# A nine-chunk RWKV and mixture-of-experts kernel: last chunk split, filler matmuls, packed column vectors, Newton's rsqrt and new instruction orders

## The chip, the cores and the metric

The kernel runs on one core of a Trainium2 chip. The metric is the device time of one execution in microseconds (us), the median of several runs. The engines are PE (TensorE, matrix multiplications and transposes), DVE (VectorE), ACT (ScalarE), POOL (GpSimd) and SP (SyncE, which here only starts DMAs). Each engine works through its own list of instructions in order, and they meet at semaphores.

## The reference, cut to what matters

The input x is [2, 2048, 128]: 4096 tokens of 128 channels. First comes an RWKV block (time mixing, then channel mixing), then a layer norm, then a mixture of 8 experts with one expert for each token, then a last layer norm.

```python
h = _layer_norm(x, ln1_g, ln1_b); hp = _shift(h)
xk, xv, xr = (h * m + hp * (1.0 - m) for m in (mix_k, mix_v, mix_r))
k = xk @ w_tk; v = xv @ w_tv; r = sigmoid(xr @ w_tr)
y = _wkv(time_decay, time_first, k, v)          # a recurrence over the 2048 tokens of a sequence
x = x + r * y
h2 = _layer_norm(x, ln2_g, ln2_b); hp2 = _shift(h2)
kk = square(relu(ck @ w_ck)); x = x + sigmoid(cr @ w_cr) * (kk @ w_cv)
x = _layernorm(x0 + x)
gates = softmax(x @ wg); idx = argmax(gates)     # first 512 tokens of an expert are kept
out = _layernorm(x + gate * (gelu(x_e @ w1[e] + b1[e]) @ w2[e] + b2[e]))   # dropped tokens: _layernorm(x)
```

## The kernel before

**Mixing loop.** The tokens are cut into chunks of four tiles of 128 tokens, `CHUNK_TILES` = [[4, 4, 4, 4], [4, 4, 4, 4]], one row for each sequence, so eight chunks, 0 to 7. A chunk goes through some thirty stages, and each engine has a list written out by hand in `ORDER` (lines 28 to 62): `zs:6` is stage `zs` of chunk 6. `run` walks the list. Nothing is reordered at run time, so an engine that waits in one stage holds back all the stages behind it. The stages that the text needs, in the order in which a chunk meets them:

- `ln1`, `ln1m` on DVE: statistics of x, then mean and variance (L654, L660). `ln1m` on POOL (function `norm`): the reciprocal root by a power (L348, L349), then the normalized rows `xn` (L367). `ln1m` on PE: transposes; on ACT: `hT`.
- `kmm`, `vmm`, `rmm` on PE (L1009, L1010): the three projections. `m1`, `s`, `aa` on DVE are the scans of the recurrence (L706, L730, L761), with `m2`, `m3`, `d1`, `d2`, `bv`, `df`, `yq`, `yy`, `ry` around them, and Exp, Ln and Tanh on ACT.
- `x1` on DVE adds the result; `x1s`, `x1m` are the second layer norm, with its `x2n` on POOL, and `xx` on POOL keeps x plus x1.
- `ck` and `kk1` on PE are the four matmuls of the hidden layer (L1061), `cr` the gate, `cv` the product with `w_cv` (L1085). `p2`, `zz`, `zs`, `zm` on DVE, `zm` on POOL (the root) and `x3` on DVE (L870) make the rows that go to the experts; `x3` on PE and ACT transposes them.
- Routing: `lg` on PE (L1098), `r0`, `r1`, `rc`, `ri`, `oh` on DVE, `oh` on PE (ranks, L1109 to L1113), `r2`, `r3`, `r4` on DVE, the last of which writes `sidx` (L931). `r4` on POOL (function `scatter`, L413) starts an indirect DMA for each tile into the dispatch tensor in HBM.

**Vectors at the start.** Eleven vectors of 128 values and the 32 rows of `b1` are loaded as 43 rows by 12 small DMAs into `vrows`; PE transposes them (L1000) after 16 warming matmuls (L998), DVE copies the result to `vcol` and makes eight scaled weight tiles `wm_sb` from it (function `vectors`, called in `ln1m:0`).

**Between the loop and the experts.** A token that finds its expert full keeps its row, scaled by a second root, `dsc`. POOL computes `dsc` for chunks 0 to 6 in one piece after `scatter(5)` (L421 to L424, 28 columns), and for chunk 7 at its end. ACT scales all 32 row tiles (`drop_rows`, L619), ahead of `x_hi(0)` (L629), the first copy that the experts need. PE runs 11 filler matmuls of 512 columns behind its list (L1124, two records each). SP waits for all scatters, then loads the dispatched rows of the eight experts. The split of `w1` into two parts is done by ACT (L586) behind the last hidden stage and by DVE (L824) in `p2:7` and `x3:7`.

**Experts.** For each expert PE transposes, multiplies three times by the split `w1` (L1162 to L1164), then by `w2` (L1139). Work is counted in nine units, the last expert being two of two tiles each. DVE adds bias and gate and takes statistics (`gated`), POOL computes the root (`e_rstd`), DVE normalizes (`finish`), and POOL sends each tile by an indirect DMA (`send`, L449). On POOL the two last roots stand ahead of the second half of unit 6.

## Time and profile before

| quantity | value |
|---|---|
| median of 3 runs | 274.74 us (273.81 to 275.28) |
| the profiled execution | 274.25 us |
| its span, first to last instruction | 272.5 us |
| PE / DVE / ACT / POOL busy | 217.9 / 192.3 / 162.1 / 190.5 us |
| mean granted clock of TensorE | 0.926 of full speed |

The profile comes from one execution, whose own time is 1.75 us above its span and 0.5 us below the median. "Busy" is time in which an engine executes; an engine can be idle since it waits for a semaphore or since its own sequencer is issuing. The granted clock is given as a share of 2.4 GHz. A timeline row gives the start, the time, the engine and line, the operation, the output and input tiles, and in brackets the idle time of the engine ahead of it with what ended it. TensorE records come in pairs for one fp32 matmul, since each is executed in two passes.

### The profile page before, as it was taken

How to read it: one execution, taken by the hardware profiler on the slowest of the kernel's cores; microseconds unless marked ns; L12 is line 12 of the kernel's file. 1: busy time of each engine (PE TensorE's matmuls, PEld its weight loads, DVE VectorE, ACT ScalarE, POOL GpSimd, SP SyncE). 2: the span in 40 equal slices, each digit the busy share in tenths (PEclk: the TensorE clock that was granted, in tenths of full speed). 3: DMA queues.
4: the chain of work that ended last, by engine and by line, in shares of the span. 5: the costliest groups of instructions: out<-in, count | busy, mean ns of one | idle time of the engine just before them, and what ended most of it. 6: DMA issues, size and time to landing. Idle time of an engine off the chain costs nothing.

```text
span 272.5 us, 4151 instructions
## 1 busy us (share of the span) xinstructions
PE 217.9 (80%) x1215; PEld 157.4 (58%) x1215; DVE 192.3 (71%) x674; ACT 162.1 (59%) x275; POOL 190.5 (70%) x256
## 2 busy tenths in 40 slices
...
PEclk9979959999999999999999999757999999999855
...
GB/s 114 266 171 265 233 0 2 2 0 1 2 0 0 0 2 11 29 22 21 2 126 301 32 45 23 9 13 29 174 322 136 19 38 37 33 40 29 21 48 9
DMA packets 26956, 17.92 MB, mean 66 GB/s; under 512 B 2242, under 2 KB 24833, under 8 KB 26934
## 3 DMA queue, kind: packets, MB, share of 16 engines
...
q0 software_dynamic: 2048, 3.67, 3.9%
q8 instruction: 10, 0.16, 0.2%
...
q10 hardware_dynamic: 60, 0.02, 0.0%
...
## 4 chain that ended last, share of the span: by engine, by line
POOL 42%; PE 32%; issue 11%; DVE 9%; ACT 2%; POOLq 0%; DVEq 0%
POOL rs L349 8%; POOL xn L367 7%; POOL x2n L367 6%; PE ps_cv L1139 5%; POOL disp L413 5%; PE ps_h L1124 4%; PE ps_cr L1139 4%; POOL lnw L348 3%; POOL x_raw L394 3%; POOL out_dram L449 3%; POOL nmr L361 2%; PE ps_h L998 2%; POOL nmr L359 2%; POOL dsc L424 2%; PE ps_ta L1004 1%
## 5 line engine op out<-in xcount | busy, mean ns | idle before, releaser
L413 POOL DMA_INDIRECT disp<-rows,sidx x32 | 35.6, 1113 | 13.6 <-issue 8.2
L349 POOL TENSOR_TENSOR rs<-lnw,mhalf 128x4 f32<-128x4 f32 (+1 forms) x33 | 35.0, 1060 | 2.7
L1061 PE MATMUL ps_h<-cx,wck_sb 128*128 128x512 f32 x64 | 30.7, 603 | 0.1
L1085 PE MATMUL ps_cv<-wcv_sb,kk 128*128 128x128 f32 x256 | 30.1, 276 | 0.0
L1085 PEld LDWEIGHTS ps_cv<-wcv_sb,kk 128*128 128x128 f32 x256 | 29.2, 192 | 0.1
L639 ACT ACTIVATE kk<-ps_h,vcol 128x512 f32<-128x512 f32 x16 | 11.0, 689 | 26.5 <-PE ps_h L1164 26.3
L367 POOL TENSOR_SCALAR xn<-x_raw,rs,nmr 128x128 f32<-128x128 f32 x32 | 24.3, 773 | 0.9
L348 POOL TENSOR_SCALAR lnw<-mv 128x4 f32<-128x4 f32 (+1 forms) x33 | 10.7, 324 | 20.3 <-DVE mv L660 18.4
L576 ACT ACTIVATE kk<-ps_h 128x512 f32<-128x512 f32 x32 | 18.5, 594 | 7.9 <-PE ps_h L1061 7.4
L449 POOL DMA_INDIRECT out_dram<-xn,tid x18 | 18.3, 1014 | 6.8 <-issue 3.2
L359 POOL TENSOR_SCALAR nmr<-mv 128x4 f32<-128x4 f32 x16 | 6.0, 377 | 20.9 <-DVE mv L660 20.9
L367 POOL TENSOR_SCALAR x2n<-x,rs,nmr 128x128 f32<-128x128 f32 x32 | 20.0, 636 | 0.9
L1009 PE MATMUL ps_vr<-hT,wm_sb 128*128 128x512 f32 x32 | 18.1, 651 | 1.6 <-ACT THR L531 1.5
L1010 PE MATMUL ps_vr<-hT,wm_sb 128*128 128x512 f32 x32 | 18.1, 650 | 0.0
L579 ACT ACTIVATE kk<-kk 128x1024 f32<-128x1024 f32 x16 | 16.9, 1058 | 0.5
L1139 PEld LDWEIGHTS ps_cv<-w_sb,kk 128*128 128x128 f32 x144 | 16.7, 192 | 0.8 <-ACT kk L639 0.5
L1061 PEld LDWEIGHTS ps_h<-cx,wck_sb 128*128 128x128 f32 x64 | 11.1, 190 | 10.3 <-issue 9.3
L1139 PE MATMUL ps_cv<-w_sb,kk 128*128 128x128 f32 x144 | 17.0, 276 | 0.1
L449 POOL DMA_INDIRECT out_dram<-x2n,tid x14 | 14.0, 1000 | 3.9 <-issue 3.0
L654 DVE BATCH_NORM_STATS2 st<-z 128x6 f32<-128x128 f32 x64 | 14.0, 279 | 0.3
L1139 PEld LDWEIGHTS ps_cr<-w_sb,kk 128*128 128x128 f32 x112 | 13.0, 192 | 1.5 <-ACT kk L639 1.2
L1139 PE MATMUL ps_cr<-w_sb,kk 128*128 128x128 f32 x112 | 13.3, 276 | 0.8 <-ACT kk L639 0.8
...
## 6 DMA issues: line engine op xcount, KB each, us to landing
...
disp<-rows,sidx POOLq DMA_INDIRECT x32, 2.3
```

Source lines behind the costliest of these rows:

```text
L348: link(g.tensor_scalar(w, var, 1.0, LN_EPS, ALU.mult, ALU.add))
L349: last = g.tensor_tensor(dst, w, mhalf[:, 0:w.shape[1]], ALU.pow)
L367: last = g.tensor_scalar(dst(j), src(j), rs[:, k, p, j:j + 1], nmr[:, k, p, 1, j:j + 1], ALU.mult, ALU.add)
L413: g.indirect_dma_start(out=disp[:, :], out_offset=bass.IndirectOffsetOnAxis(ap=sidx[p][:, j:j + 1], axis=0), in_=rows[:, t0[c] + j, :], in ...
L449: g.indirect_dma_start(out=out_rows, out_offset=bass.IndirectOffsetOnAxis(ap=tid[:, e, j0 + j:j0 + j + 1], axis=0), in_=eo[u % NEO][:, j, ...
L576: a.activation(kk[p][:, f, 0:ntok[c]], ps_h[f % 2][:, 0:ntok[c]], ACT.Relu).then_inc(s("relu"), 1)
L579: a.activation(both, both, ACT.Square).then_inc(s("kka"), 1)
L1009: t_.matmul(dst[:, 0:ntok[c]], wm_sb[:, r, 0, :], hT[c % 2][:, 1:ntok[c] + 1], start=True, stop=False)
L1010: t_.matmul(dst[:, 0:ntok[c]], wm_sb[:, r, 1, :], hT[c % 2][:, 0:ntok[c]], start=False, stop=True)\
L1061: t_.matmul(ps_h[f % 2][:, 0:ntok[c]], wck_sb[:, f * P:(f + 1) * P], cx[c % 2][:, 0:ntok[c]], start=True, stop=True).then_inc(s("hmm"), 1)
L1085: last = t_.matmul(ps_cv[:, j * C:(j + 1) * C], kk[p][:, f, j * TILE:(j + 1) * TILE], wcv_sb[:, f, :], start=(f == 0), stop=(f == FB - 1))
L1139: last = t_.matmul([ps_cv, ps_cr][u % 2][:, j * C:(j + 1) * C], kk[p][:, f, t], w2_sb[:, e, f, :], start=(f == 0), stop=(f == FB - 1))
```

## The change

- The last chunk of the second sequence becomes two chunks of two tiles: nine chunks, 0 to 8, and 7 and 8 are half as long. Half-size instructions take their place, and everything that is done once for each chunk is done nine times.
- The host stacks the eleven vectors and `b1` as columns of one array and the four small weight matrices in another (layout only). One DMA loads `vcol`, one loads `wt_sb`. The 12 small DMAs, the transpose and the copy are gone. Scaled weights 0 and 1 are made ahead of the rows of chunk 0, the other six behind them. The rows `xn` of chunk 0 are normalized on DVE; POOL makes the root only.
- A PE stage `hot:g` issues `HOT[g]` filler matmuls (identity by identity, 128 columns): 6 at each of six places among the first stages, ahead of `ck:0`, and 16 at two places near the end, `hot:6` and `hot:7`. From `hot:6` on they wait for all ReLUs of the last chunk. The 11 long fillers stay.
- POOL no longer computes `dsc`. DVE does behind its list, for all 32 tiles at once, with three small instructions and a reciprocal root by integer estimate and three Newton steps (11 instructions, each waiting for the one before). ACT scales the 28 tiles of chunks 0 to 6, DVE the four of chunks 7 and 8.
- The roots of expert units 6, 7 and 8 are computed by DVE in the same way (12 instructions each, directly behind the statistics). POOL's list then holds only the sends. Units 7 and 8 are each finished before the next is begun.
- The split of `w1` becomes a stage of its own, `wh` on ACT and `wl` on DVE, one expert at a time, spread over the end of the list.
- All four orders are rewritten.

```diff
-CHUNK_TILES = [[4, 4, 4, 4], [4, 4, 4, 4]]
+CHUNK_TILES = [[4, 4, 4, 4], [4, 4, 4, 2, 2]]
+X1_ON = "DPPPPPPPP"
+DROP_ON_DVE = 2
+OWN_RSTD = 3
+HOT = [6, 6, 6, 6, 6, 6, 16, 16]
+HOT_EARLY = 6
 ORDER = dict(
+    dve="""ln1:0 ln1m:0 n1:0 ln1:1 ln1m:1 m1:0 m2:0 m3:0 ln1:2 ln1m:2 n1:1 s:0 ln1:3 m1:1 ln1m:3 m2:1 d1:0 m3:1
+    d2:0 ln1:4 x2d:0 ln1:5 s:1 bv:0 aa:0 ln1m:4 df:0 yq:0 d1:1 yy:0 m1:2 ry:0 m2:2 d2:1 x1:0 m3:2 n1:2
+    bv:1 n1:3 x1s:0 ln1m:5 x1m:0 aa:1 s:2 ln1:6 n1:4 x2d:1 df:1 m1:3 yq:1 yy:1 d1:2 ry:1 ck:0 d2:2 x1:1
...
+    zz:4 r0:3 r1:3 df:8 yq:8 x1:7 yy:8 x1s:7 ck:6 wl:0 rc:3 p2:5 x1m:7 ry:8 ri:3 oh:3 zs:4 zz:5 zm:4
+    r2:3 zs:5 x1:8 x1s:8 x1m:8 ck:7 x3:4 wl:1 r3:3 zm:5 p2:6 zz:6 wl:2 r4:3 wl:3 x3:5 zs:6 r0:4 zm:6
+    r1:4 rc:4 ri:4 oh:4 ck:8 p2:7 r2:4 r3:4 r4:4 zz:7 r0:5 zs:7 zm:7 r1:5 rc:5 ri:5 x3:6 oh:5 r2:5 r3:5
+    r4:5 wl:4 r0:6 x3:7 r1:6 rc:6 ri:6 oh:6 r2:6 r3:6 p2:8 zz:8 r4:6 zs:8 r0:7 r1:7 zm:8 rc:7 ri:7 wl:5
+    wl:6 oh:7 r2:7 r3:7 x3:8 r4:7 r0:8 r1:8 wl:7 x2d:8 rc:8 ri:8 oh:8 r2:8 wl:8 r3:8 r4:8""",
+    pe="""ln1m:0 kmm:0 vmm:0 ln1m:1 hot:0 kmm:1 rmm:0 hot:1 vmm:1 ln1m:2 hot:2 rmm:1 kmm:2 vmm:2 ry:0 ln1m:3
+    rmm:2 hot:3 kmm:3 hot:4 vmm:3 x1m:0 hot:5 ln1m:4 ry:1 rmm:3 ck:0 kmm:4 kk1:0 cr:0 x1m:1 cv:0 ln1m:5
...
+    vmm:7 lg:2 ry:5 cv:3 x1m:4 oh:2 rmm:7 cr:3 ck:4 cr:4 vmm:8 x1m:5 ry:6 kk1:4 cr:5 ck:5 rmm:8 kk1:5
+    x3:3 cv:4 x1m:6 ry:7 lg:3 cv:5 ck:6 ry:8 oh:3 kk1:6 x1m:7 cr:6 cv:6 ck:7 x3:4 cr:7 kk1:7 lg:4 x1m:8
+    x3:5 cv:7 oh:4 ck:8 cr:8 kk1:8 lg:5 hot:6 x3:6 oh:5 lg:6 cv:8 oh:6 x3:7 lg:7 hot:7 oh:7 hot:8 x3:8
+    lg:8 oh:8""",
...
+    pool="""ln1m:0 ln1m:1 ln1m:2 ln1m:3 ln1m:4 xx:0 x1m:0 ln1m:5 x1m:1 zm:0 ln1m:6 xx:1 ln1m:7 x1m:2 ln1m:8 xx:2
+    zm:1 x1m:3 zm:2 r4:0 xx:3 x1m:4 xx:4 x1m:5 r4:1 zm:3 x1m:6 xx:5 xx:6 r4:2 x1m:7 xx:7 zm:4 x1m:8 xx:8
+    zm:5 r4:3 zm:6 r4:4 zm:7 r4:5 zm:8 r4:6 r4:7 r4:8""")
...
-            def send_rows(c):
-                scatter(c)
-                if c == NCH - 3:
-                    drop_scale(0, NCH - 1)
-            run("pool", ln1m=ln1, x1m=norm2, xx=xx, zm=rstd3, r4=send_rows)
-            drop_scale(NCH - 1, NCH)
+            run("pool", ln1m=ln1, x1m=norm2, xx=xx, zm=rstd3, r4=scatter)
...
-            for u in range(NU - 2):
+            for u in range(NU - OWN_RSTD):
                 e_rstd(u)
                 if u >= 1:
                     send(u - 1, 1)
                 send(u, 0)
-            e_rstd(NU - 2)
-            e_rstd(NU - 1)
-            send(NU - 3, 1)
-            for u in (NU - 2, NU - 1):
+            send(NU - OWN_RSTD - 1, 1)
+            for u in range(NU - OWN_RSTD, NU):
                 send(u, 0)
                 send(u, 1)
...
-            for c in range(NCH):
+            for c in range(NCH - DROP_ON_DVE):
                 drop_rows(c)
...
+            def chain(ins):
+                turns[0] += 1
+                ins.then_inc(s("newton"), 1)
+                dve.wait_ge(s("newton"), turns[0])
+            def rsqrt(var, y, t, done):
+                chain(v.tensor_scalar(t.bitcast(U32), var.bitcast(U32), 1, None, ALU.logical_shift_right))
+                chain(v.tensor_scalar(y.bitcast(U32), t.bitcast(U32), -1.0, float(0x5F3759DF), ALU.mult, ALU.add))
+                for k in range(3):
+                    chain(v.tensor_tensor(t, y, y, ALU.mult))
+                    chain(v.scalar_tensor_tensor(t, t, -0.5, var, ALU.mult, ALU.mult))
+                    last = v.scalar_tensor_tensor(y, t, 1.5, y, ALU.add, ALU.mult)
+                    if k < 2:
+                        chain(last)
+                last.then_inc(done, 1)
+            def drop_scale():
+                chain(v.tensor_tensor(dsc[:, 0, :], rs3[:, :], rs3[:, :], ALU.mult))
+                chain(v.tensor_tensor(dsc[:, 1, :], dsc[:, 0, :], mv3[:, :, 1], ALU.mult))
+                chain(v.tensor_scalar(dsc[:, 0, :], dsc[:, 1, :], LN_EPS, None, ALU.add))
+                rsqrt(dsc[:, 0, :], dsc[:, 2, :], dsc[:, 1, :], s("dsc"))
...
+            drop_scale()
+            for c in range(NCH - DROP_ON_DVE, NCH):
+                dve.wait_ge(s("dsc"), 1)
+                dve.wait_ge(scat[c], 16 * nt[c])
+                for k in range(t0[c], t0[c] + nt[c]):
+                    last = v.tensor_scalar(rows[:, k, 0:C], rows[:, k, 0:C], dsc[:, 2, k:k + 1], None, ALU.mult)
+                last.then_inc(s("dropv"), 1)
             rest(0)
...
+            def hot(g):
+                if g >= HOT_EARLY:
+                    pe.wait_ge(s("relu"), FB * NCH)
+                for _ in range(HOT[g] if g < len(HOT) else 0):
+                    t_.matmul(ps_h[0][:, 0:P], ident[:, :], ident[:, :], start=True, stop=True)
```

## Rows read from the trace of the kernel before

**Rows 1.** Page, part 2: TensorE's granted clock in 40 slices, in tenths.

```profile
PEclk9979959999999999999999999757999999999855
```

**Rows 2.** Windows: stretch, length, busy us (instructions) of each engine, PEclk, DMA share, GB/s.

```profile
0.00:40.00 40.00, 27.14 (x84) 15.12 (x85) 26.47 (x86) 21.15 (x32) 17.04 (x44) 0.89 0.82 179
40.00:139.10 99.10, 92.02 (x497) 61.68 (x496) 94.77 (x300) 82.21 (x131) 89.00 (x115) 0.99 0.02 7
139.10:168.46 29.36, 27.15 (x199) 21.91 (x198) 22.14 (x92) 19.73 (x36) 23.69 (x29) 1.00 0.40 120
168.46:185.32 16.86, 6.20 (x36) 4.77 (x35) 9.04 (x45) 3.99 (x10) 12.59 (x12) 0.67 0.04 14
```

**Rows 3.** Timeline of the start: start us, us, engine, line, tiles, [idle before].

```profile
2.90 5.78 PE L998 MATMUL ps_h<-ident 128*128 128x128 f32 x32 [2.90 <-POOL rows L336]
...
10.37 1.10 PE L1009 MATMUL ps_k<-hT,wm_sb 128*128 128x512 f32 x2 [0.92 <-DVE wm_sb L675]
...
13.42 1.22 DVE L706 TENSOR_TENSOR_SCAN Mx<-vcol,ps_k 128x512 f32<-128x512 f32 x1
...
14.29 2.17 POOL L367 TENSOR_SCALAR xn<-x_raw,rs,nmr 128x128 f32<-128x128 f32 x4
...
19.06 1.27 DVE L730 TENSOR_TENSOR_SCAN Sx<-EF 128x512 f32<-128x512 f32 x1 [2.83 <-ACT EF L501]
...
36.14 0.54 POOL L359 TENSOR_SCALAR nmr<-mv 128x4 f32<-128x4 f32 x1 [15.12 <-DVE mv L660]
```

**Rows 4.** The chain of waits, in order of time: the first `x2n` of POOL.

```profile
47.78 1.75 POOL x2n L367 x4
```

**Rows 5.** Windows of PE alone: stretch, length, busy us, granted clock.

```profile
36.70:41.20 4.50, 4.50 (x8) 0.51 0.00 0
174.00:179.00 5.00, 0.00 (x0) 0.53 0.00 0
179.00:188.00 9.00, 7.10 (x22) 0.51 0.07 23
```

**Rows 6.** Timeline from the last `cv` to the first expert.

```profile
171.63 4.83 POOL L424 TENSOR_TENSOR dsc<-dsc,mhalf 128x28 f32<-128x28 f32 x1
...
176.82 1.01 POOL L349 TENSOR_TENSOR rs<-lnw,mhalf 128x4 f32<-128x4 f32 x1
...
184.04 11.60 PE L1124 MATMUL ps_h<-wck_sb,ident 128*128 128x512 f32 x22
...
184.84 9.44 ACT L619 ACTIVATE rows<-rows,dsc 128x128 f32<-128x128 f32 x32
...
185.16 0.16 DVE L931 SCALAR_TENSOR_TENSOR sidx<-slot,pen 128x4 uint32<-128x4 f32 x1
...
189.98 0.98 POOL L413 DMA_INDIRECT disp<-rows,sidx  x1 [0.30 <-issue]
...
196.12 0.60 ACT L629 ACTIVATE xhi<-ps_ta 128x512 fp32r<-128x512 f32 x1 [1.84 <-PE ps_ta L1004]
```

**Rows 7.** Timeline of the end: root and sends of the last units.

```profile
250.60 1.31 DVE L974 TENSOR_SCALAR x2n<-z,mv,rs 128x128 f32<-128x128 f32 x4 [1.44 <-POOL rs L349]
...
251.63 0.42 DVE L956 TENSOR_TENSOR z<-ps_cr,G 128x256 f32<-128x256 f32 x1
...
253.25 0.25 DVE L660 BATCH_NORM_AGGREGATE mv<-st 128x2 f32<-128x6 f32 x2
...
264.59 0.97 POOL L449 DMA_INDIRECT out_dram<-xn,tid  x1 [0.30 <-DMA out_dram<-x2n,tid]
```

**Rows 8.** Timeline: two routing instructions of DVE, each waiting for the one before.

```profile
182.97 0.19 DVE L889 TENSOR_TENSOR lg<-ps_cr,mx 128x32 f32<-128x32 f32 x1
...
183.19 0.19 DVE L894 SCALAR_TENSOR_TENSOR cand<-lg,iota_m 128x32 f32<-128x32 f32 x1
```

**Rows 9.** Groups of instructions by shape: busy us, mean ns of one, idle before.

```profile
L1085 PE MATMUL ps_cv<-wcv_sb,kk 128*128 128x128 f32 x256 | 30.1, 276 | 0.0
...
L842 DVE SCALAR_TENSOR_TENSOR z<-z,x_raw 128x512 f32<-128x512 f32 x8 | 5.5, 690 | 0.1
```

More of the change, by code:

```diff
@@ L66, in rwkv_moe_kernel @@
+def rwkv_moe_kernel(nc, x, vecs, w_mix, w_ck, w_cv, wg, w1, w2, b2, out):
     B, T, C = x.shape
@@ L248, in rwkv_moe_kernel @@
                 assert place[e][sooner, c - lag] < place[e][later, c]
+        assert place["pe"]["hot", HOT_EARLY - 1] < place["pe"]["ck", 0]
+        assert place["pe"]["kk1", NCH - 1] < place["pe"]["hot", HOT_EARLY]
         def run(eng, **fns):
@@ L580, in relu_square, with w1_round @@
                 return go
-            def split_w1():
-                for e in range(E):
-                    act.wait_ge(w1_in[e], 16)
-                    a.activation(w1hi_sb[:, e, :], w1raw[e], ACT.Copy).then_inc(s("e_w1hi"), 1)
-            def relu_square_last(c):
-                relu_square(1)(c)
-                if c == NCH - 1:
-                    split_w1()
+            def w1_round(e):
+                if e >= E:
+                    return
+                act.wait_ge(w1_in[e], 16)
+                a.activation(w1hi_sb[:, e, :], w1raw[e], ACT.Copy).then_inc(s("e_w1hi"), 1)
             def cr(c):
@@ L683, in ln1m, with n1 @@
                 if c >= 2:
-                    dve.wait_ge(s("xn"), c - 1)
+                    dve.wait_ge(*xn_done(c - 2))
                 mean_var(0, c, nt[c], mv1[c % 2], s("ln1_st"), s("ln1_mv"))
+            def n1(c):
                 if c == 0:
-                    vectors()
+                    vectors(0, 2)
+                if X1_ON[c] == "D":
+                    p = c % 2
+                    dve.wait_ge(s("rst1"), c + 1 - X1_ON[:c].count("P"))
+                    if c >= 2:
+                        dve.wait_ge(s("xnT"), c - 1)
+                    for j in range(nt[c]):
+                        last = v.tensor_scalar(xn[p][:, j, :], x_sb[:, t0[c] + j, :], mv1[p][:, j, 0:1],
+                                               rs[:, 0, p, j:j + 1], ALU.subtract, ALU.mult)
+                    last.then_inc(xn_by["D"], 1)
+                if c == 0:
+                    vectors(2, 8)
             def carry(c, buf, start, done):
```

196 lines of the change are left out of this document (94 added, 102 removed).

## The prediction

> **What bounds the kernel now.** I read the windows by stage first, then the timelines of the start, of the way from the last `cv` to the first expert and of the end, then the chain of waits. From 40 to 139.1 us DVE is busy 94.8 of 99.1 us, PE 92.0, POOL 89.0 [rows 2]: three engines near full, each with a fixed list. At 139.1 PE has finished `kk1:5` and `x1m:6` is next; both kernels pass that place in their PE lists with the same chunks behind them, so I use it as an anchor. Up to 40 us DVE works only 26.5 us, PE 27.1 and POOL 17.0 [rows 2]: a slow start. Between the last `cv` (168.46) and the last `sidx` (185.32) PE is busy 6.2 of 16.9 us at a mean granted clock of 0.67 and DVE 9.0 [rows 2, 6]: a chain, no throughput. TensorE's granted clock is full but for the start, that stretch and the end [rows 1]. From `sidx:7` to the first expert copy (196.12) ACT scales rows for 9.44 us and PE runs its fillers for 11.60 [rows 6]. The experts behind it are not edited, but for the last three roots. So there are four places: start, last stretch of the loop, scaled rows, end.
>
> **Start.** The transposed vectors don't hold `kmm:0` up much: PE warms from 2.90 for 5.78 us whatever DVE does, then transposes chunk 0, and `kmm:0` starts at 10.37 [rows 3]. I keep it at 10.3, a gain of 0.1. One DMA in place of 12 is free as long as it lands before DVE's first statistics are done; if it lands 1 us later, that is 1 us. Behind that, DVE gets to `ln1:1` some 2.2 us sooner, since the eight scaled weights are made while PE still warms. I put `xn` of chunk 1 at 14.3 instead of 14.29 + 2.17 = 16.46 [rows 3]. The first scan follows `kmm:0` at 12.3 instead of 13.42, since the statistics of chunk 2 no longer stand ahead of it, and the scan `s:0` starts at 16.8 instead of 19.06 [rows 3]. Carried on list by list with the durations of before, `x1:0` comes 3.1 us earlier.
>
> The larger part is POOL's. It sat idle for 15.12 us until 36.14, since DVE's list had `ln1m:3` late [rows 3]. The new list has `ln1m:3` and `ln1m:4` ahead of `x1:0`, so both norms (some 4 us each: a root of 1.01 and four tiles of 2.17 in all, with small steps [rows 3, 6]) run in that idle time and no longer ahead of `x1m:0`. `x1m:0` then reaches POOL at about 38.5 and its rows are ready at 42.5, not at 47.78 + 1.75 = 49.53 [rows 4]: 7 us earlier.
>
> How much of that is left at the anchor, the lead L, is the largest unknown of the sum. Low end: 3 us, what DVE's list gains by 40 us. High end: DVE's own work. Up to the last `sidx` DVE works 26.5 + 94.8 + 22.1 + 9.0 = 152.4 us now [rows 2]. The ninth chunk adds to it: a 256-wide instruction takes 0.42 against 0.690 for a 512-wide one [rows 7, 9], so two halves cost 0.15 more, times 17 wide stages is 2.6 us, and 14 small routing instructions at 0.2 add 2.8; `xn` of chunk 0 adds 1.1. That is 158.5 us, less some 0.5 for small pieces. Of it 41.6 us stand behind the anchor (its stages summed), 116.9 ahead. With 9 us idle in the start (13.5 now) and the 4.3 of the middle [rows 2], DVE could be at the anchor at 130.2: L = 8.9. PE gives 7 less 0.8 for the ninth chunk: 6. I take **L = 6**, nearest to what PE's list allows. The fillers `hot:0` to `hot:5` are 36 matmuls of 0.36 us (5.78 / 16 [rows 3]) down to 0.23 (30.1 us over 128 matmuls [rows 9]), 8.3 to 13 us; I cost them at nothing, since PE is idle 12.9 of its first 40 us [rows 2] and they stand where it waits for ACT or POOL. Without that cover they cost their 8.3 us. They may give time back: from 36.70 to 41.20 matmuls ran at 0.51 of full clock, the lower level of 1.2 GHz, after PE had been idle [rows 5].
>
> **Split chunk.** The two halves cost fixed time on each instruction, as above; it lies inside the 158.5. The Trainium skill speaks against splitting: its page "VectorE: DVE Perf Modes", section "The TRN2 errata — SBUF-src ops pay a fixed extra latency per instruction", advises tiles of at least 512 elements, since each instruction pays its fixed part once. By that page's (N + 151) / 0.96 ns, an estimate of 0.16 us for each added wide instruction, the sum would be the same within 0.2 us; the trace agrees, with 0.15.
>
> **Last stretch of the loop.** Time from the anchor, by the new lists and the durations of before. PE: 21.6 us to the end of `cv:7`; then `oh:4`, `ck:8`, `cr:8`, `kk1:8`, `lg:5` to 25.5; `hot:6`, 16 x 0.23 = 3.7, to 29.2; `x3:6`, whose rows DVE has at 28.2, so the fillers cost 1.0 here; `oh:5`, `lg:6`, `cv:8` to 33.0; `oh:6` to 34.0, since DVE has its one-hot at 33.7. DVE: `r2:6` and `r3:6` wait for that, so `p2:8` comes at 35.3, `r4:6` at 36.3, `zm:8` at 37.5, `oh:7` at 39.4 (`hot:7` ends at 39.0, hidden), `x3:8` at 41.7, `oh:8` at 44.7, the last `sidx` at 46.6. That has no stall that I didn't find; I add 1.0, from the 2.2 us that PE stands in the same stretch now [rows 2]: 47.6. Now it is 185.32 - 139.10 = 46.2 [rows 6]. So the split buys nothing by itself. It takes away POOL's 4.83 us root that held `x3:7` until the short root at 176.82 [rows 6], but puts three routings in series behind `cv:8` and a quarter of a filler group ahead of it. With L: the last `sidx` at 139.1 - 6 + 47.6 = 180.7, **4.6 us earlier**.
>
> **Scaled rows.** Three paths lead from the last `sidx` to the first expert copy. ACT: `dsc` is now made by DVE behind the whole list, 14 instructions one after another. No such instruction is in the trace; its nearest are routing steps, 183.19 - 182.97 = 0.22 us apart [rows 8], so 3.1 us (bounds 0.1 and 0.4 each: 1.4 to 5.6). Then 28 of 32 tiles, 9.44 x 28/32 = 8.3 us [rows 6]. In all 11.5 us with a wake-up. PE: its fillers start 1.6 ahead of `sidx` and take 11.6 [rows 6], so transposes end at 10.6. POOL: eight sends of 1.27, queued behind the last root, end 2.6 behind `sidx`; from the last send's end to the copy it is 196.12 - 190.97 = 5.2 now [rows 6], so 7.8. ACT's is the longest: 11.5 against 196.12 - 185.32 = 10.8 now [rows 6]. **0.7 us later.** SP's nine stores wait for the same scaled rows and stay ahead of the first expert's sends. DVE's four tiles lie in the wait for ACT.
>
> **End.** For unit 6 DVE now waits 1.44 us for POOL's root [rows 7]; with its own it needs 12 steps x 0.22 = 2.65 us. What is saved is on POOL, which is free to send. Statistics of unit 6 end at 250.60 - 1.44 = 249.16; then 2.65 + 1.31 (rows of unit 6), and twice [1.87 (251.63 to 253.50) + 2.65 + 0.6]: 263.4 [rows 7]. The two last sends follow at 263.6 and 264.8; the last one starts at 264.59 now [rows 7]. **0.2 us later** (bounds 0.1 and 0.4 for each of 36 steps: down to 3.9 earlier, where POOL's own queue of ten sends holds it, and up to 6.7 later).
>
> **The sum.** Against the profiled execution of 274.25 us (span 272.5, 1.75 around it): -4.6 + 0.7 + 0.2 = -3.7, so **270.5 us**. That execution lies 0.5 us below the median of 274.74.
>
> **Rivals.** *DVE packs fully*: its idle time in the start goes and PE follows. L = 9, so 267.5; 266.5 if the last stretch has no stall. For it: DVE and PE swap the lead all along. Against: PE's middle has only 7.1 us of idle time [rows 2] to follow with. *The lead shrinks to DVE's 3 us*, since chunks compete for three full engines: 273.5. *The lead is lost and the change is slower*: from `hot:3` on, 18 fillers stand ahead of `ck:0`; should POOL's rows of chunk 0 be ready before PE's list gets to them, each group of 1.4 to 2.2 us delays the whole loop. It decides when PE gets to `hot:3` later than about 38 us; three groups then take back 4 to 6 us, L = 0, and 274.25 + 1.4 + 0.9 = 276.5. *A cold start of the experts*: ACT's path leaves PE with transposes alone, then idle for some 2 us, ahead of the first expert matmul. PE idle from 174 to 179 was followed by 9 us at 0.51 of full clock [rows 5], and the long fillers started cold. If the first 4 us of expert matmuls run so, 2.1 us are lost: 272.6. The Trainium skill, "TensorE: Matmul & The Clock Gate", section "HAM oscillation — how this bites in real kernels", says that a wait between bursts of matmuls lets the gate fall back, so that the next burst starts at half rate; the trace agrees with its 0.51.
>
> **How the numbers follow.** Forecast (L near 6) 0.40; full packing 0.22; lead of 3 us 0.15; lead lost 0.11; cold experts 0.12. The range of 266 to 274.5 leaves out the lost lead, and some of the ends of full packing and of the Newton steps. A measurement of this kernel can tell about 0.5%, 1.4 us, from no change, so faster means below 273.4: forecast, packing and cold experts, 0.74. The lead of 3 us is the same, 0.15; the lost lead slower, 0.11.
>
> **What would show it.** Right: POOL's first `x2n` ends near 42.5; the anchor (end of `cv:4`, then `x1m:6`) near 133; the last `sidx` near 181; the first `xhi` 11.5 us behind it, released by ACT's scaled rows; Newton steps 0.22 us apart; the last send 68.7 us behind the first `xhi`. Wrong: an anchor at 139, more than 50 us from anchor to `sidx`, an `xhi` released by a DMA or by PE, steps of 0.1 or 0.4 us, or a granted clock near 0.5 behind the first `xhi`.

## The result, and the profile after

The changed kernel takes 283.09 us (median of 4, 280.89 to 284.01), the kernel before 274.61 beside it: a ratio of 1.031, 95% interval 1.026 to 1.035. It is 3.1% slower. Each median, here and below, is that of the executions in the chip's faster state. The forecast was 270.5 us and the range ended at 274.5. The profiled execution took 282.79 us, its span is 281.0, against 272.5 before.

The page after, parts 1 and 2 (the first line is busy us, share and instructions of each engine; the slices are now 7.0 us long):

```profile
PE 232.2 (83%) x1371; PEld 178.0 (63%) x1371; DVE 206.0 (73%) x765; ACT 161.1 (57%) x291; POOL 178.8 (64%) x247
...
DVE  2749996798997799998939886766024667778940
...
POOL 4456789570985557878898968786000577777550
PEclk9999998899997999799999999997979999999955
```

DVE has 14 us more work than before and POOL 12 us less. The clock row is as full as [rows 1] (mean 0.943 of full speed, 0.926 before), so the clock doesn't explain the difference. What differs is the middle: DVE's digits fall to 6 and 7 in slices 7, 8, 13 and 14 and to 3 in slice 21, and POOL's to 5 and once to 0, where the page before had 8s and 9s for DVE and mostly 9s for POOL:

```profile
DVE  1656999898999999999999566631126777776600
POOL 5490069999999999669989877956201677777870
```

The windows after, cut where [rows 2] was cut by work, not by time: start, from 40 us to the anchor (end of `cv:4`, then `x1m:6`), anchor to the last `p2` (181.00, 0.8 us behind the end of the last `cv`), to the last `sidx`, to the first expert matmul.

```profile
0.00:40.00 40.00, 30.42 (x138) 19.93 (x139) 29.49 (x108) 20.93 (x33) 24.50 (x50) 1.00 0.82 179
40.00:147.38 107.38, 96.05 (x520) 68.35 (x519) 92.83 (x284) 82.10 (x139) 76.97 (x106) 0.95 0.06 18
147.38:181.00 33.62, 32.38 (x262) 29.01 (x260) 27.21 (x128) 21.68 (x46) 26.63 (x37) 1.00 0.20 66
181.00:191.40 10.40, 7.02 (x51) 5.83 (x52) 6.70 (x40) 2.30 (x5) 8.31 (x9) 0.97 0.11 33
191.40:204.50 13.10, 10.69 (x28) 4.80 (x26) 4.78 (x22) 9.25 (x30) 2.94 (x3) 0.89 0.64 166
```

In the first 40 us DVE and POOL did 3.0 and 7.5 us more than before, as the new order meant them to. Then the lead is gone: from 40 us to the anchor DVE is idle 14.6 us (107.38 - 92.83), POOL 30.4 and PE 11.3, where before they were idle 4.3, 10.1 and 7.1 [rows 2]. The anchor is PE's first transpose for `x1m:6` (timeline, PE); before it stood at 139.1:

```profile
147.21 0.60 PE L1056 MATMUL ps_ta<-ident,x2n 128*128 128x128 f32 x4
```

So the 8.5 us between the two spans are made of:

| stretch | before | after | difference | forecast |
|---|---|---|---|---|
| start to anchor | 139.1 | 147.4 | +8.3 | -6 |
| anchor to end of last `sidx` | 46.2 | 44.2 | -2.0 | +1.4 |
| end of last `sidx` to first `xhi` | 10.8 | 11.5 | +0.7 | +0.7 |
| first `xhi` to last send | 68.5 | 69.9 | +1.5 | +0.2 |

One row carries the miss. The starts of `x1` show where it grows (timeline of DVE, line 814 and its like; the last two kernels are experiments 1 and 9 below):

| | x1:0 | x1:1 | x1:2 | x1:3 | x1:4 | last `sidx` |
|---|---|---|---|---|---|---|
| before | 37.8 | 48.8 | 67.9 | 79.9 | 94.8 | 185.2 |
| after | 36.1 | 51.8 | 76.9 | 92.7 | 112.8 | 191.4 |
| old orders, new steps | 34.5 | 45.4 | 64.6 | 76.5 | 91.4 | 179.7 |
| old start, new rest | 34.1 | 45.1 | 63.5 | 92.8 | 114.0 | 196.2 |

At `x1:0` the changed kernel leads by 1.7 us; two chunks later it is 9.0 behind, at `x1:4` 18. Not all of that is lost: the new lists put other work ahead of `x1:4`, and `x1:7` is 8.1 behind (150.06 against 141.92). The timeline after, of the first 50 us, has the first two reasons (SPq is the queue in which SP issues; a bracket is idle time and its releaser):

```profile
12.44 2.03 POOL L387 TENSOR_SCALAR xn<-x_raw,rs,nmr 128x128 f32<-128x128 f32 x4
...
17.07 1.23 DVE L743 TENSOR_TENSOR_SCAN Sx<-EF 128x512 f32<-128x512 f32 x1 [1.05 <-ACT EF L505]
21.05 0.87 DVE L654 BATCH_NORM_STATS2 st<-x_raw 128x6 f32<-128x128 f32 x4 [2.75 <-DMA x_raw<-in_x_dram]
...
4.39 7.45 SPq L311 DMA_DIRECT2D disp<-fill  x8
11.88 8.88 SPq L300 DMA_DIRECT2D x_raw<-in_x_dram  x6
...
39.45 1.13 POOL L379 TENSOR_SCALAR nmr<-mv 128x4 f32<-128x4 f32 x1 [0.28 <-DVE mv L660]
40.65 1.17 POOL L368 TENSOR_SCALAR lnw<-mv 128x4 f32<-128x4 f32 x1
41.90 1.02 POOL L369 TENSOR_TENSOR rs<-lnw,mhalf 128x4 f32<-128x4 f32 x1
43.00 0.24 POOL L381 TENSOR_TENSOR nmr<-nmr,rs 128x4 f32<-128x4 f32 x1
43.35 3.80 POOL L387 TENSOR_SCALAR x2n<-x,rs,nmr 128x128 f32<-128x128 f32 x4
```

The first steps came near the forecast: `xn` of chunk 1 ends at 14.5 (14.3), `s:0` starts at 17.1 (16.8), and `kmm:0` and the first scan start 0.5 us ahead of it, at 9.8 and 11.8 (10.3 and 12.3). Then DVE stands 2.75 us at `ln1:3`: the new order asks for chunk 3 some 9 us sooner, and SP issues its load only behind the eight fills of the dispatch buffer, which occupy it until 11.84. And POOL's first `x2n` starts 1 us late and ends at 47.15, not 42.5: the rows of one norm took 3.80 us instead of 1.75 [rows 4] and two small steps 1.13 and 1.17 instead of 0.2.

The waits between 30 and 185 us say what fills the rest (engine, line, what it waited for; us in total, times, longest):

```profile
DVE cx L832 <- ACT cx L569: 7.7, 5, 2.8
DVE z L876 <- issue: 5.3, 3, 4.4
...
PE ps_ta L1056 <- POOL x2n L387: 8.0, 5, 3.0
...
ACT h2T L563 <- PE ps_ta L1056: 13.1, 6, 5.6
...
POOL nmr L379 <- DVE mv L660: 16.5, 8, 5.6
POOL lnw L368 <- DVE mv L660: 9.2, 2, 8.3
```

These rows, but for `z <- issue`, form a ring: POOL waits for DVE's statistics, PE for POOL's rows `x2n`, ACT for PE, and DVE's next instruction (`cx`, of `ck`) for ACT. The longest wait of `z` (`p2`), 4.4 us, ends at 147.47, right behind PE's `cv:4`, so it is a wait for PE. That each engine stands in front of an instruction that isn't ready while others behind it in its list are is read from the lists, not measured. Before, the ring was there too, and smaller: PE waited 4.0 us in 3 waits for `x2n`, ACT 5.6 in 4 for PE, and DVE for ACT:

```profile
DVE cx L817 <- ACT cx L565: 2.3, 2, 1.3
```

At the loop's end and the first expert (timeline after):

```profile
191.41 0.16 DVE L972 SCALAR_TENSOR_TENSOR sidx<-slot,pen 128x2 uint32<-128x2 f32 x1 [0.72 <-DMA disp<-rows,sidx]
191.49 0.18 DVE L865 TENSOR_TENSOR dsc<-rs 128x32 f32<-128x32 f32 x1
...
194.68 0.19 DVE L858 SCALAR_TENSOR_TENSOR dsc<-dsc 128x32 f32<-128x32 f32 x1
194.90 8.29 ACT L619 ACTIVATE rows<-rows,dsc 128x128 f32<-128x128 f32 x28 [4.55 <-DVE dsc L858]
...
203.09 0.57 ACT L629 ACTIVATE xhi<-ps_ta 128x512 fp32r<-128x512 f32 x1
...
204.54 0.76 PE L1220 MATMUL ps_h<-xhi,w1hi_sb 128*128 128x512 f32 x1 [2.45 <-DVE xlo L984]
205.10 0.63 PE L1221 MATMUL ps_h<-xlo,w1hi_sb 128*128 128x512 f32 x1
...
207.99 0.40 PE L1222 MATMUL ps_k<-xhi,w1lo_sb 128*128 128x512 f32 x1
```

The 14 instructions of `dsc` take 3.4 us and the 28 scaled tiles 8.3, so `xhi` follows the end of `sidx` by 11.5 us, before 10.8 [rows 6]. PE waits 2.45 us for it and starts cold: 0.63 us for a matmul that takes 0.40 three microseconds later. In the end (timeline after) DVE's own roots and POOL's waits for them:

```profile
259.90 0.16 DVE L858 SCALAR_TENSOR_TENSOR rs<-lnw,rs 128x4 f32<-128x4 f32 x1
260.10 1.11 DVE L1023 TENSOR_SCALAR x2n<-z,mv,rs 128x128 f32<-128x128 f32 x4
262.00 1.03 POOL L457 DMA_INDIRECT out_dram<-x2n,tid  x1 [1.96 <-DVE x2n L1023]
...
271.75 0.97 POOL L457 DMA_INDIRECT out_dram<-xn,tid  x1 [2.32 <-DVE xn L1023]
273.03 0.97 POOL L457 DMA_INDIRECT out_dram<-xn,tid  x1 [0.30 <-issue]
```

From the statistics of unit 6 (ready at 257.67) to the last send it is 15.36 us, before 15.43 [rows 7].

### The profile page after: what moved, and what is told of

Read it like the earlier page. It is cut to its first block, busy times and chain, and to the rows that moved or that the text cites. A ratio compares the mean times of both kernels' runs of the same rounds, so it can differ in the third digit from the quotient of the medians.

```text
span 281.0 us, 4606 instructions
## 1 busy us (share of the span) xinstructions
PE 232.2 (83%) x1371; PEld 178.0 (63%) x1371; DVE 206.0 (73%) x765; ACT 161.1 (57%) x291; POOL 178.8 (64%) x247
## 4 chain that ended last, share of the span: by engine, by line
PE 30%; DVE 16%; POOL 13%; issue 11%; ACT 6%; DMA 1%; POOLq 0%; DVEq 0%; ACTq 0%
PE ps_cv L1197 5%; POOL disp L436 4%; PE ps_cr L1197 4%; PE ps_cv L1137 3%; POOL x2n L387 3%; PE ps_h L1113 3%; POOL rs L369 3%; ACT rows L619 3%; DVE st L654 2%; POOL lnw L368 2%; PE ps_ta L1056 2%; PE ps_h L1220 1%; PE ps_h L1222 1%; PE ps_h L1221 1%; PE ps_cr L1126 1%
## 5 line engine op out<-in xcount | busy, mean ns | idle before, releaser
L368 POOL TENSOR_SCALAR lnw<-mv 128x4 f32<-128x4 f32 (+1 forms) x33 | 12.4, 376 | 37.9 <-DVE mv L660 36.2
L1113 PE MATMUL ps_h<-cx,wck_sb 128*128 128x512 f32 (+1 forms) x72 | 32.3, 576 | 1.2 <-ACT kk L580 0.7
L580 ACT ACTIVATE kk<-ps_h 128x512 f32<-128x512 f32 (+1 forms) x36 | 19.1, 547 | 8.1 <-PE ps_h L1113 7.8
L387 POOL TENSOR_SCALAR x2n<-x,rs,nmr 128x128 f32<-128x128 f32 x32 | 22.6, 720 | 1.0
L379 POOL TENSOR_SCALAR nmr<-mv 128x4 f32<-128x4 f32 (+1 forms) x17 | 6.6, 389 | 25.2 <-DVE mv L660 25.1
L1061 PE MATMUL ps_vr<-hT,wm_sb 128*128 128x512 f32 (+1 forms) x36 | 17.9, 581 | 4.7 <-ACT V L528 3.6
L1113 PEld LDWEIGHTS ps_h<-cx,wck_sb 128*128 128x128 f32 x72 | 13.1, 197 | 11.6 <-issue 9.8
L387 POOL TENSOR_SCALAR xn<-x_raw,rs,nmr 128x128 f32<-128x128 f32 x28 | 18.0, 657 | 0.9
L1175 PEld LDWEIGHTS ps_h<-ident 128*128 128x128 f32 x136 | 17.3, 204 | 1.4 <-issue 1.4
L1175 PE MATMUL ps_h<-ident 128*128 128x128 f32 x136 | 17.9, 289 | 0.0
L583 ACT ACTIVATE kk<-kk 128x1024 f32<-128x1024 f32 (+1 forms) x18 | 17.3, 963 | 0.6
L1062 PE MATMUL ps_vr<-hT,wm_sb 128*128 128x512 f32 (+1 forms) x36 | 16.7, 544 | 0.0
```

Source lines behind the costliest of these rows:

```text
L368: link(g.tensor_scalar(w, var, 1.0, LN_EPS, ALU.mult, ALU.add))
L387: last = g.tensor_scalar(dst(j), src(j), rs[:, k, p, j:j + 1], nmr[:, k, p, 1, j:j + 1], ALU.mult, ALU.add)
L580: a.activation(kk[p][:, f, 0:ntok[c]], ps_h[f % 2][:, 0:ntok[c]], ACT.Relu).then_inc(s("relu"), 1)
L1061: t_.matmul(dst[:, 0:ntok[c]], wm_sb[:, r, 0, :], hT[c % 2][:, 1:ntok[c] + 1], start=True, stop=False)
L1113: t_.matmul(ps_h[f % 2][:, 0:ntok[c]], wck_sb[:, f * P:(f + 1) * P], cx[c % 2][:, 0:ntok[c]], start=True, stop=True).then_inc(s("hmm"), 1)
L1175: t_.matmul(ps_h[0][:, 0:P], ident[:, :], ident[:, :], start=True, stop=True)
```

## Experiments

All are kernels of the changed kernel's code with one thing set back or altered. Where no interval is given, it is one execution beside the kernel before.

**1. Old orders, eight chunks, the small edits kept.** The four lists of the kernel before, four tiles in each chunk, no fillers; one DMA for the vectors, roots of the end and `dsc` on DVE stay.

```diff
-CHUNK_TILES = [[4, 4, 4, 4], [4, 4, 4, 2, 2]]
+CHUNK_TILES = [[4, 4, 4, 4], [4, 4, 4, 4]]
-DROP_ON_DVE = 2
+DROP_ON_DVE = 1
-HOT = [6, 6, 6, 6, 6, 6, 16, 16]
+HOT = []
-ORDER = (the four new lists)
+ORDER = (the four lists of before)
```

> The changed kernel with the four orders and the eight chunks of the kernel before, and without the small fillers; one-DMA vectors, chunk 0 normalized on DVE, the scale of the dropped rows and the last three roots on DVE stay. Theory 1 (the rewritten orders cost the time): the middle is that of before, so the time falls below before: the 4.8 us root is off POOL ahead of the last rows (3 to 4 us), the scaled rows path costs 0.7, the first experts may run cold (1.5). Expected 271 to 273 us, last sidx at 181 to 183. Theory 2 (ninth chunk) and theory 3 (fillers) expect the same of this run; it bounds what the small edits cost or give. If the small edits were the cause, it would be at 280 or more.

Measured: 269.12 us, ratio 0.983 (0.978 to 0.988) to before. So the small edits are worth 5 us, and what is left of the change costs 14.0 (283.09 - 269.12). `x1:0` comes at 34.5, 3.3 us sooner than before, and this lead stays unchanged through all chunks (table above); from the last `p2` to the last `sidx` it is 13.9 instead of 16.0 us. Before, DVE waited 2.14 us in this stretch for POOL's root, which stood behind the one of 4.83 us [rows 6].

**2. The new orders without chunk 8**, last chunk of four tiles.

```diff
-CHUNK_TILES = [[4, 4, 4, 4], [4, 4, 4, 2, 2]]
+CHUNK_TILES = [[4, 4, 4, 4], [4, 4, 4, 4]]
 ORDER: every step of chunk 8 left out
```

> The new orders with chunk 8 taken out of every list and a last chunk of four tiles; four tiles of scaled rows on DVE as before. Theory 1 (orders): the middle stays slow, PE reaches the end of cv:4 near 146 instead of 139, time 279 to 285 us. Theory 2 (the ninth chunk's fixed costs and its extra instructions in the middle fill the engines): the end of cv:4 comes back to 139 to 141, time 274 to 276.

Measured: 294.39 us, above both expectations. `x1:4` comes at 118.2, later than with nine chunks (112.8), so the split isn't what makes the middle of these orders slow. The last `p2` comes at 180.8, as in the changed kernel (181.0); the 11 us are lost behind it. From there to the last `sidx` it is 21.6 us, with the two late groups of fillers (5.45 and 5.91 us) ahead of `x3:6` and of the last ranks; 18.5 without fillers (experiment 9), 10.4 in the changed kernel.

**3. The changed kernel without fillers.**

```diff
-HOT = [6, 6, 6, 6, 6, 6, 16, 16]
+HOT = []
```

> The changed kernel without the 68 small fillers, all else the same. Theory 3 (the 18 fillers ahead of ck:0 hold the loop back, the rival of the prediction): 4 to 6 us come back, 277 to 279 us, first ck on DVE near 46. Theories 1 and 2: nothing in the middle changes but the clock, within 1.5 us of the changed kernel, 281.5 to 284.5.

Measured: 285.21 us at a mean clock of 0.895, against 0.943 with them. The fillers don't cost here; if anything they give 2 us, with one execution behind that. In it chunk 3's load came later too (DVE waited 3.81 us for it, not 2.75), so what the fillers give by themselves isn't measured; the 4 to 6 us that the rival put on them would show all the same.

**4. One knot undone.** PE's `ry:1` ahead of `x1m:0`, DVE's `ck:0` behind `x1m:1`.

```diff
-pe:  vmm:3 x1m:0 hot:5 ln1m:4 ry:1 rmm:3
+pe:  vmm:3 ry:1 x1m:0 hot:5 ln1m:4 rmm:3
-dve: ry:1 ck:0 d2:2 x1:1 m2:3 x1s:1 bv:2 x1m:1
+dve: ry:1 d2:2 x1:1 m2:3 x1s:1 bv:2 x1m:1 ck:0
```

> The changed kernel with one knot undone: on PE ry:1 goes ahead of x1m:0, on DVE ck:0 goes behind x1m:1, so that chunk 1's residual no longer waits for POOL's second norm of chunk 0. Both forms of theory 1 expect x1:1 at 48 to 49 instead of 51.8. If that knot carries the loss, the end of cv:4 comes 3 us or more earlier and the time is near 280; if the loss is made again by later knots (chunks 2 to 4), x1:2 stays near 76 and the time within 1 us of the changed kernel.

Measured: 286.40 us, 3 us slower, in one execution. But `x1:0`, which the edit doesn't touch, came 2.6 us late (38.7): DVE waited 3.74 us for chunk 3's load, and behind 4.65 us of waiting PE's clock fell to 0.50. Counted from `x1:0`, `x1:1` came 2.9 us sooner (12.7 instead of 15.7 us), as expected for the knot, and `x1:2` 0.7 later (41.6 instead of 40.8), with DVE waiting 2.82 us at `bv:2` for ACT. Read so, undoing the knot gains what was expected and the gain is lost again one chunk later; no run in which the load came as early as before tests it, and other knots were not undone.

**5. The changed kernel, loads first.**

```diff
-load(2)
-(eight fills of the dispatch buffer)
-load(3) to load(8)
+load(2) to load(8)
+(eight fills of the dispatch buffer)
```

> The changed kernel with one edit: SP issues all loads of x ahead of the eight fills of the dispatch tensor, which nothing needs for 80 us. In the changed kernel DVE waits 2.75 us for x of chunk 3 at 18.3 us, since its list now has ln1:3 there and the load stands behind the fills. If that wait is carried to the end (theory 1a), the time falls by 2 to 3 us, to 279 to 281. If the middle is held by the lists' later knots whatever the start gives (theory 1b), it stays within 1 us of the changed kernel, 282 to 284.

Measured: 280.54 us, and the last `sidx` 2.2 us sooner (189.2). DVE has no wait at `ln1:3`. The late load is real and is 2 to 2.5 of the 14 us, with one execution behind it: those of the changed kernel go from 280.89 to 284.01.

**6. The new start with the old rest.** Eight chunks, no fillers. Each engine's list begins with what the new list has in its first 70 us and goes on with the old one; SP's order as in the changed kernel.

```diff
 CHUNK_TILES, DROP_ON_DVE, HOT as in 1
-ORDER = (the four lists of before)
+ORDER = (first 70 us of each new list, then what is left in the order of before)
```

> Run e1 (old lists, eight chunks, no small fillers), but each engine begins with what the new lists do in their first 70 us and goes on with the old lists for the rest. Theory 1a (the head of the new lists costs): like the changed kernel up to x1:1, time 272 to 277. Theory 1b (the cost is made from 70 us on, where the new lists put scans of later chunks and routing ahead of the hidden layer's food): within 2 us of e1's 269.1.

Measured: 278.35 us, 9.2 more than experiment 1, with a wait of 3.02 us at `ln1:3`. The last `sidx` comes 9.1 us later than in 1.

**7. The same, loads first**: experiment 6 with SP's order of experiment 5.

> Each engine's list begins with the new orders' first 70 us and goes on with the old ones, eight chunks, no fillers, small edits (278.4 us in one look, 9 above the old orders), now with SP's loads of chunks 2 to 7 ahead of the fills. Theory (the wait of ln1:3 for its load, 3.0 us, is a part of what the new start costs and the orders the larger): 275 to 276.5. Rival (the late load is the whole cost, since all that follows is queued behind it): 269 to 271. Rival (it's made up further on): no change, 278.

Measured: 272.61 us, ratio 0.995 (0.992 to 0.997). The wait is gone and takes 5.7 us with it, more than its own 3.0. Most of the rest is TensorE's clock. PE waits for ACT's copy `V` of chunk 1, and that comes later with the load; the matmuls behind the wait, first in experiment 6, then here:

```profile
29.11 2.07 PE L1058 MATMUL ps_vr<-hT,wm_sb 128*128 128x512 f32 x2 [4.54 <-ACT V L525]
```

```profile
25.72 1.13 PE L1057 MATMUL ps_vr<-hT,wm_sb 128*128 128x512 f32 x2 [2.17 <-ACT V L524]
```

In experiment 6 the granted clock is 0.52 from 29.10 to 34.00, here 1.00 from 25.70 to 30.00. `x1:0` comes at 37.9 and at 33.1, 4.8 us apart, and the last `sidx` 5.0. In the changed kernel PE waited 3.64 us at the same place, behind a group of fillers, and its clock stayed at 1.00.

Both with loads first, the new start costs 3.8 us by its order (272.61 against 268.77 in experiment 13). Where the old rest follows, the chunks don't fall back further: `x1:2` is 6.9 us behind experiment 1, `x1:3` and `x1:4` 4.2 and 4.6, the last `sidx` 4.1.

**8. The old start with the new rest**, nine chunks, no fillers: the mirror image of 6.

```diff
 HOT as in 3
-ORDER = (the four new lists)
+ORDER = (first 70 us of each old list, then what is left in the new order)
```

> Nine chunks; each engine's list begins with the old orders' first 70 us and goes on with the new orders; no fillers. To be read beside the changed kernel without fillers (285.2). Theory A (the new orders' rest, behind 70 us, asks for the steps of the first chunks' experts routing ahead of the next chunks' x1, and costs by itself whatever the start is; the ninth chunk is in it): no better than the changed kernel, 283 to 288, with x1:2 some 65 but x1:3 at 90 or later. Theory B (the lead is lost in the new orders' first 70 us alone, and what follows is as good as the old orders): 272 to 276.

Measured: 285.68 us, ratio 1.040 (1.036 to 1.044): no better than the changed kernel without fillers, 285.21. The good start buys nothing.

**9. The same with eight chunks.**

> The same old start and new rest with eight chunks (the steps of chunk 8 left out of the lists, chunk 7 with four tiles), no fillers, to be read against the nine-chunk kernel beside it: the difference is the ninth chunk's cost in the new orders. Theory A (new rest costs by itself): 284 to 296, at least as slow as with nine chunks, since the rest was laid out for nine. Rival (the ninth chunk is the whole cost, here as in the old orders, 13 us): 270 to 273.

Measured: 286.39 us, ratio 1.043 (1.038 to 1.047). `x1:2` starts at 63.52, a microsecond ahead of experiment 1, and `x1:3` at 92.8, 16.3 behind it. The timeline has the place: first POOL and PE of experiment 9, then POOL of experiment 1 for the same norm.

```profile
73.26 1.92 POOL L384 TENSOR_SCALAR xn<-x_raw,rs,nmr 128x128 f32<-128x128 f32 x4
82.68 0.55 POOL L376 TENSOR_SCALAR nmr<-mv 128x4 f32<-128x4 f32 x1 [7.50 <-DVE mv L657]
...
85.89 2.88 POOL L384 TENSOR_SCALAR x2n<-x,rs,nmr 128x128 f32<-128x128 f32 x4
...
88.83 1.11 PE L1053 MATMUL ps_ta<-ident,x2n 128*128 128x128 f32 x4 [3.01 <-POOL x2n L384]
```

```profile
71.30 0.63 POOL L376 TENSOR_SCALAR nmr<-mv 128x4 f32<-128x4 f32 x1
...
74.64 1.76 POOL L384 TENSOR_SCALAR x2n<-x,rs,nmr 128x128 f32<-128x128 f32 x4
```

`x1` of chunk 2 is there within 1.1 us in both. Its statistics are aggregated (`x1m:2`) at 70.1 in the old order and at 82.2 in the new one (77 steps of DVE stand ahead of it in the one list, 92 in the other), and POOL, with nothing else it may do, waits 7.50 us; then PE waits 3.01 for POOL. The windows of 70 to 110 us, experiment 1 and then experiment 9 (busy us of PE, PEld, DVE, ACT, POOL):

```profile
70.00:110.00 40.00, 38.31 (x203) 25.72 (x202) 38.47 (x120) 36.69 (x59) 37.05 (x47) 1.00 0.02 8
```

```profile
70.00:110.00 40.00, 33.55 (x163) 22.52 (x164) 33.29 (x93) 27.93 (x42) 17.75 (x28) 0.91 0.00 1
```

The place lies at the seam of the two orders, and a seam can cost something by itself; no run separates that. But `x1:3` comes at 92.8 here and at 92.7 in the changed kernel, which has no seam, and the two end within 1.5 us of each other without fillers (286.39 and 285.21).

**10. The old orders with a ninth chunk.** The steps of chunks 7 and 8 put between those of the others, which keep their order.

```diff
 CHUNK_TILES = [[4, 4, 4, 4], [4, 4, 4, 2, 2]], DROP_ON_DVE = 2, HOT = []
-ORDER = (the four new lists)
+ORDER = (the four lists of before, chunk 8 put in)
```

> The kernel of the first experiment (269.1 us) with nine chunks (4, 4, 4, 4, 4, 4, 4, 2, 2) : the old orders for chunks 0 to 6 word for word relative to each other, the steps of chunks 7 and 8 put between them. Carried on by the lists, with durations of the traces, chunks 0 to 6 come as before, the routing of chunk 6 4.7 us sooner, but the last sidx 5.0 later (three routings in series at the end, and 5 us more of DVE's work). Theory (the rewritten orders cost the 14 us, the split a smaller part of its own): last sidx at 183 to 187, 272 to 277 us. Rival (the split is what slows the changed kernel): 280 or more. Rival (the split is free in good orders): 268 to 270.

Measured: 282.32 us, ratio 1.028 (1.022 to 1.035). The rival's number came true: 13.2 us more than with eight chunks. Up to `x1:4` it is 1.5 us late, at `x1:6` 4.3; the last `p2` comes 17.0 us behind that of experiment 1, and routing gives back 4.2 of it. From 135 us to the last `sidx` (window) DVE works only 39.45 of 57.4 us and TensorE's clock falls to 0.89:

```profile
135.00:192.40 57.40, 43.52 (x275) 33.61 (x274) 39.45 (x179) 31.49 (x66) 40.07 (x49) 0.89 0.21 67
```

That is a chain: `x1:8` starts 21.4 us after `x1:7`, where the changed kernel has 6.8. So this placing of chunk 8 is poor, and 13.2 us is an upper bound for the split, not its price. What it shows is that keeping the order of the other steps is not enough when a chunk is added.

**11. The old orders with all fillers**, six groups of 6 in the start, 16 behind `cv:7` and 16 behind `oh:6`.

```diff
-HOT = []
+HOT = [6, 6, 6, 6, 6, 6, 16, 16]
-pe: ln1m:1 rmm:0 kmm:1 ln1m:2 ... cv:7 x3:6 lg:6 oh:6 x3:7
+pe: ln1m:1 hot:0 rmm:0 kmm:1 hot:1 ln1m:2 ... cv:7 hot:6 x3:6 lg:6 oh:6 hot:7 x3:7
```

> The kernel of the first experiment (269.1 us) with the changed kernel's filler matmuls: six groups of 6 in the first 40 us behind the same kinds of steps, a group of 16 behind cv:7 and one behind oh:6. Theory from the run without fillers (2.4 us slower in the new orders): fillers stand in idle time and keep the granted clock up, so 267 to 269. Rival: in the old orders PE has less idle time in the start (x1:0 comes 1.6 us sooner than in the changed kernel), so the groups of 1.4 to 2.2 us stand on the path: 270 to 272, with x1:0 later than 34.5.

Measured: 275.47 us, ratio 1.006 (1.002 to 1.010), 6.4 more than without. The two late groups in its timeline (a filler of the code is two records):

```profile
166.53 3.74 PE L1172 MATMUL ps_h<-ident 128*128 128x128 f32 x32
...
175.13 6.47 PE L1172 MATMUL ps_h<-ident 128*128 128x128 f32 x32
```

The second group stands behind a wait of PE of 2.53 us, runs at a granted clock of 0.57, takes 6.47 us, and `x3:7` is queued behind it.

**12. The early groups alone**: experiment 11 with `HOT = [6, 6, 6, 6, 6, 6]`.

> The old orders with eight chunks and the six early groups of fillers alone (with all eight groups 275.9, with none 269.1). In the run with all of them x1:0 came 1.7 us late and kept 1.6 of it to the end of cv:7, and the group of 16 behind oh:6 ran at half clock for 6.47 us ahead of x3:7. Theory (the two late groups cost the larger part, 5 us, and the early ones 1.7): 270.3 to 271.3. Rival (the early ones cost most): 274 or more.

Measured: 270.79 us, ratio 0.987 (0.983 to 0.990). The early ones cost 1.7 us here, the late ones 4.7. With full lists a filler is no longer in idle time.

**13. The old orders, loads first**: experiment 1 with SP's order of experiment 5.

> The kernel of the first experiment (old orders, eight chunks, small edits: 269.1 us), with SP issuing the loads of chunks 2 to 7 ahead of the eight fills of the dispatch buffer. Theory (the loads behind the fills cost only where DVE's list asks for chunk 3 early): in that run ln1:3 never waited for its load, so the time stays at 269.1 within 0.5 us. Rival (the fills' own traffic slows the start, whoever asks): up to 1 us faster. Rival on the other side (late fills meet the first sends of the dispatch, which wait for them): slower by more than 1 us.

Measured: 268.77 us, ratio 0.981 (0.977 to 0.985), not distinguishable from experiment 1: no one asks for the loads early. These two beat both kernels.

**14 and 15. Orders from a table.** I carried lists on with a table of dependencies and of durations read from the traces, and exchanged steps as long as the table's end came sooner: once eight chunks from the old lists, once nine from the new ones; no fillers, loads first.

> Eight chunks, the small edits of e1, loads of x first, no small fillers, and lists of my own, got by moving single items of the old lists wherever that shortens the last sidx by a table of dependencies and of durations read from the profiles. If theory 1 is right and the order of the lists is what carries time in this loop, this beats e1: the last sidx 6 to 10 us earlier than e1's 179.7 and 260 to 264 us. If instead the loop is held by work on three full engines, it stays within 2 us of e1, 267 to 270.

> The same as e7, but nine chunks with the last one split as in the change, and lists got in the same way from the new lists. Theory 1 (orders, not the split): 264 to 269 us, far below the changed kernel's 283 with the same chunks. Theory 2 (the ninth chunk is the cost): at best a few us below 283. Against e7 it tells what the split is worth in good lists: I expect 3 to 5 us slower than e7, as the ninth chunk adds about 5 us of fixed time on a DVE that is nearly full, and saves less behind it.

Measured: 271.22 us (0.990, 0.986 to 0.993) and, in a single execution, 283.63 us. Both expectations missed, by 7 and by over 14 us. The eight-chunk lists were to bring the last `sidx` 6 to 10 us ahead of experiment 1's 179.7; it came at 181.3. What a list tuned to fixed durations wins in the table, the chip didn't give.

## Why the prediction was wrong

**The step that failed** is "How much of that is left at the anchor, the lead L", with its choice "L = 6, nearest to what PE's list allows". Measured at the anchor: 8.3 us behind, L = -8.3. It failed in three ways.

- *Busy sums in place of the order.* I carried the lists on only to 40 us and behind the anchor. Between them I took DVE's work (116.9 us ahead of the anchor) and the old idle times, as if the lists packed as before. Both terms were too small. DVE did 29.5 + 92.8 = 122.3 us ahead of the anchor, 5.4 more, since only 33.9 us stood behind it instead of 41.6. And it was idle for 25.1 us, where L = 6 allowed 133.1 - 116.9 = 16.2: 8.9 more. Together that is the 14.3 us between 6 and -8.3. The lists themselves held the warning. Counted on DVE, without `n1` and the steps `x2d`, which hold nothing here, 70 steps stand ahead of `x1:2` before and 83 after, 87 and 105 ahead of `x1:3`, 111 and 138 ahead of `x1:4`. The new lists bring `x3:0`, `r0:0` and the scans `s:4` and `m1:5` ahead of `x1:2`, and more routing of chunk 0 ahead of `x1m:2` (93 steps in all, not 77). Experiment 9 shows that the new rest costs 17 us behind the old start (286.4 against 269.1, both with eight chunks and no fillers), more than the 14.0 us that the change loses against the old orders; 7 shows that the new start costs 3.8 by itself. The parts don't add. Which steps of the rest carry the loss, and in which engine's list, was not isolated beyond the wait at `x1m:2`.
- *A queue that I didn't look at.* "Both norms run in that idle time" needs chunk 3's load 9 us sooner. SP has eight fills ahead of it; I had passed them by. 2.75 us of wait; 2.2 at the last `sidx` in the changed kernel (experiment 5), 5.0 with the old rest (6 against 7), where the clock fell too.
- *Durations that depend on the neighbour.* `x2n`, forecast for 42.5, was ready at 47.15, 2.4 us sooner than before instead of 7. The kernel before had shown it: its `nmr` and `lnw` of the same norm took 1.21 and 2.12 us (POOL at 41.69 and 42.97), and I had counted 0.2.

**Right, or nearly:** the start up to `s:0`, within 0.5 us; `x1:0` came only 1.7 us sooner, not 3.1. The *scaled rows*, 11.5 forecast and measured, with steps of 0.22 to 0.25 us (one 0.48) against 0.22, and 0.20 us in the last roots. The *end*, +0.2 forecast, -0.1 measured. The *cold start of the experts*, a rival with 2.1 us: it came beside the main miss, at 1.56 us (first matmul to the statistics of unit 6: 53.13 against 51.57). That is also why "the last send 68.7 us behind the first `xhi`" came at 69.9. By the Trainium skill, "TensorE: Matmul & The Clock Gate", section "HAM oscillation — how this bites in real kernels", a pause between bursts lets the gate fall back. The trace agrees: here 2.45 us of idle time went ahead of matmuls of 0.63 us at a granted clock of 0.52. In experiment 1, with 1.41 us, there is no such loss (68.4 us from `xhi` to the last send). But experiment 4 had 2.28 us and no loss, and experiment 5 had 2.06 us and the loss (69.9). The pause alone doesn't tell.

**Anchor to last `sidx`**, 47.6 forecast, 44.2 measured. The path was counted from DVE's and PE's durations, and the 1.0 us added for stalls didn't occur. DVE had 33.9 us of work left at the anchor, not 41.6; that this gave the rest of the 3.4 us is argued, not shown. This error ran against the one in L (14.3 us) and hid 3.4 us of it; that is luck.

**The rival that came nearest** was the lost lead, 6.6 us too low with 276.5, and not by its mechanism. It put the loss on `hot:3` to `hot:5` in front of `ck:0`. Without fillers the changed kernel is no faster (experiment 3), so it isn't they. In full lists they do cost (experiments 11 and 12): "I cost them at nothing" held only because the new lists leave PE idle.

**The split.** In the new orders nine and eight chunks are within 1 us of each other (8 against 9): with nine the last `p2` comes 8.8 us later (186.5 against 177.7), and from there to the last `sidx` it is 9.8 instead of 18.5 us. In the old orders my placing of it cost 13.2 us. What it would cost or bring in lists made for it and as good as the old ones stays open.
